# Value products of windowed attention on all four 64x64 tiles of TensorE

## The edit

Each group of four value products now uses all four 64x64 tiles of the array: besides the two heads of pair k (row half 0 to partitions 0 to 63, row half 1 to 64 to 127), the two heads of pair k + 2 go crossed over (row half 0 to partitions 64 to 127, row half 1 to 0 to 63). Each row half writes a bank of its own. PSUM has no bank more, so the two banks are the ring's next one and a third bank between them (the former bankO); the output is a member "v" of the ring, at the place in the order where the value products stand, and the separate semaphores for it go. The rows of the output projection's weights are laid out to match on the host. In the recurrence a bank of its own becomes the ring's middle bank.

```diff
@@ the layers: banks and order of the ring @@
-        bankO = f.ps("bankO", [P, BANK])
...
         GROUPS = [("t", 1, 1), ("t", 0, 1), ("p", 0, 2), ("t", 2, 1),
-                  ("t", 3, 1), ("p", 1, 2), ("u", 0, 3)]
+                  ("v", 0, 2), ("t", 3, 1), ("p", 1, 2), ("u", 0, 3),
+                  ("v", 1, 2)]
...
+        def valued(n):
+
+            return copies("v", (n - 1) % 2, (n - 1) // 2) + 1 if n > 0 else 0
+
+        def bankO(half, i):
+
+            n = group("v", half, i) % 2
+            return keep["turned"][:, n:n + 2, half * 2 * P:(half + 1) * 2 * P]
@@ TensorE, values @@
-                need(pe, o_out, 2 * i + half)
-                win = vwin[:, i % 2, :, :]
+                need(pe, t_out, copies("v", 1 - half, i - 1 + half) + 1 if i or half else 0)
+                if two_before("v", half, i):
+                    pe.wait_ge(*two_before("v", half, i))
+                win, out = vwin[:, i % 2, :, :], bankO(half, i)
                 seen = [(win[0:DH, 2, :], win[DH:P, 2, :]), (vtok[0:DH, u, 0, :], win[DH:P, 0, :]),
                         (win[0:DH, 1, :], win[DH:P, 1, :]), (win[0:DH, 0, :], vtok[DH:P, u, 1, :])]
-                for k in range(HQ):
-                    pair = half * HQ + k
+                for k in range(HP):
                     for w in range(WPB):
-                        for par in range(2):
-                            rows = slice(par * DH, (par + 1) * DH)
-                            last = pe.matmul(bankO[rows, k * P + w * WIN:k * P + (w + 1) * WIN], seen[w][par][:, pair * DH:(pair + 1) * DH],
-                                             pT[rows, pair, w * WIN:(w + 1) * WIN], start=True, stop=True, skip_group_check=True)
-                last.then_inc(av_ps, 1)
+                        for across in range(2):
+                            for par in range(2):
+                                pair = half * HQ + across * HP + k
+                                rows = slice(par * DH, (par + 1) * DH)
+                                to = (par + across) % 2 * DH
+                                last = pe.matmul(out[to:to + DH, par, k * P + w * WIN:k * P + (w + 1) * WIN], seen[w][par][:, pair * DH:(pair + 1) * DH],
+                                                 pT[rows, pair, w * WIN:(w + 1) * WIN], start=True, stop=True, skip_group_check=True)
+                last.then_inc(t_ps, 1)
@@ TensorE, output @@
-                pe.wait_ge(o_out, 2 * i + 2)
+                pe.wait_ge(t_out, max(copies("v", half, i) for half in range(2)) + 1)
@@ ScalarE, copy_o @@
-                act.wait_ge(av_ps, 2 * i + half + 1)
+                act.wait_ge(t_ps, valued(2 * i + half + 1))
...
-                act.activation(oT[:, 4 * half:4 * half + 4, :], bankO[:, :].rearrange("p (k t) -> p k t", k=4),
-                               ACT.Copy).then_inc(o_out, 1)
+                act.activation(oT[:, 4 * half:4 * half + 4, :].rearrange("p (b k) t -> p b (k t)", b=2), bankO(half, i), ACT.Copy).then_inc(t_out, 1)
@@ the recurrence @@
-        ni1 = f.ps("ni1", [P, BANK])
+        ni1 = keep["turned"][:, 1, :]
@@ build @@
-            "a0": [f.ps("a0even", [P, BANK]), f.ps("a0odd", [P, BANK])],
+            "turned": f.ps("turned", [P, 3, BANK]),
...
+        keep["a0"] = [keep["turned"][:, 0, :], keep["turned"][:, 2, :]]
@@ host layout of the output projection @@
-    o["att_wo"] = a["L0_ffn_Wo"].reshape(DEPTH, NPAIR, P, D).transpose(0, 2, 1, 3)
+    wo = a["L0_ffn_Wo"].reshape(DEPTH, 2, 2, 2, 2, DH, D)
+    wo = np.stack([wo[:, :, :, :, 0], wo[:, :, ::-1, :, 1]], 2).swapaxes(3, 4)
+    o["att_wo"] = wo.reshape(DEPTH, NPAIR, P, D).transpose(0, 2, 1, 3)
```

More of the change, by code:

```diff
@@ L464, in stage_layers @@
         rsum_done, normed = f.sem("rsum_done"), [f.sem(f"normed_by_{e}") for e in ("vector", "pool")]
-        av_ps, o_out, wo_ps, x_att = f.sem("av_ps"), f.sem("o_out"), f.sem("wo_ps"), f.sem("x_att")
+        wo_ps, x_att = f.sem("wo_ps"), f.sem("x_att")
         dev_ps, centred, squared = f.sem("dev_ps"), f.sem("centred"), f.sem("squared")
@@ L566, in _ @@
                     scales(l + 1)
-                need(sp, av_ps, 2 * (i - 1))
+                need(sp, t_ps, valued(2 * (i - 1)))
                 sp.wait_ge(v_out, NV * (i + 1))
@@ L837, in copy_p @@
                 src = copied(i, "p", half)
-                need(act, av_ps, 2 * (i - 1) + half + 1)
+                need(act, t_ps, valued(2 * (i - 1) + half + 1))
                 act.activation(pT[:, half * HQ:(half + 1) * HQ, :], src, ACT.Copy).then_inc(t_out, 1)
@@ L1127, in copy_v @@
                     dve.wait_ge(ready, 2)
-                need(dve, av_ps, 2 * (i - UNITS + 1))
+                need(dve, t_ps, valued(2 * (i - UNITS + 1)))
                 if i >= UNITS:
```

## The program it belongs to

```python
def attn_layer(x, Wqkv, qs, ksc, Wo):
    q, k, v = jnp.split(x @ Wqkv, 3, -1)
    q = l2norm(q) * qs                       # then rotary on q and k
    k = l2norm(k) * ksc
    out = local_attention(q, k, v)
    return out.transpose(0, 2, 1, 3).reshape(b, n, INNER) @ Wo

def local_attention(q, k, v):
    bk2, bv2 = (look(bk), look(bv))          # each window of 32 sees itself and the one before: 64 keys
    sim = jnp.einsum('bhwie,bhwje->bhwij', bq, bk2) * QK_SCALE
    sim = jnp.where(mask, -jnp.finfo(sim.dtype).max, sim)
    attn = jax.nn.softmax(sim, -1)
    out = jnp.einsum('bhwij,bhwje->bhwie', attn, bv2)
```

## Where the time went without the edit

| | before |
|---|---|
| median of 3 runs | 933.03 us |
| profiled execution, time | 928.71 us |
| its span on the slowest core | 926.9 us |
| TensorE busy | 806.0 us, 87% |
| VectorE busy | 771.3 us, 83% |
| ScalarE busy | 627.1 us, 68% |
| GpSimd busy | 438.5 us, 47% |
| value products (two groups), instructions | 3072 |
| granted TensorE clock, mean of the core | 0.79 |

### One profiled run, no edit

How to read it: one execution, slowest core, us unless ns; L and a number is a source line. 1 busy time by engine, 2 the same in 40 slices (tenths; PEclk the granted TensorE clock), 3 DMA queues, 4 the chain that set the end, 5 groups by cost and what they waited for, 6 DMA issues and landing times. The chain is left out here.

```text
span 926.9 us, 43776 instructions; the slowest of 8 cores (919.6 to 926.9 us)
## 1 busy us (share of the span) xinstructions
PE 806.0 (87%) x17904; PEld 667.3 (72%) x17906; DVE 771.3 (83%) x3197; ACT 627.1 (68%) x2426; POOL 438.5 (47%) x455
## 2 busy tenths in 40 slices
PE   6679899989989999999999868888888888888786
PEld 2357788878878988888888757666766767766543
DVE  7588687888798887788785279999999999999575
ACT  2148798898989999999899535555555555555343
POOL 0199999788989999989895100000000000000112
PEclk9779899999999999999999855555555555555599
DMA  5114042231413313222241010000000000000000
GB/s 157 50 40 115 26 114 70 83 90 36 116 50 101 105 37 108 75 84 84 48 128 37 2 33 4 5 4 4 5 4 4 5 5 5 4 5 5 1 0 12
DMA packets 26568, 43.10 MB, mean 46 GB/s; under 512 B 6504, under 2 KB 9600, under 8 KB 26368
## 3 DMA queue, kind: packets, MB, share of 16 engines
q1 hardware_dynamic: 26368, 40.31, 15.9%
HBM read 21.15 MB, written 0.26 MB: 23 GB/s over the span
## 5 line engine op out<-in xcount | busy, mean ns | idle before, releaser
L1807 DVE TENSOR_SCALAR sb_rec_scaled_w<-sb_keep_lru_w,sb_rec_state 128x128 f32<-128x128 f32 x1024 | 246.6, 281 | 1.5
L981 POOL TENSOR_TENSOR sb_lay_rn<-sb_lay_floor,sb_keep_power 128x8 f32<-128x8 f32 x96 | 164.4, 1712 | 7.5 <-ACT sb_lay_prob L853 6.7
L1853 DVE TENSOR_TENSOR_SCAN sb_rec_state<-sb_rec_factor,sb_rec_state 128x2 f32<-128x2 f32 x1024 | 143.8, 161 | 8.9 <-ACT sb_rec_factor L1713 5.2
L853 ACT ACTIVATE sb_lay_prob<-ps_lay_bankS,sb_lay_nmax,sb_lay_rn 128x64 f32<-128x64 f32 x384 | 150.1, 420 | 1.1 <-DVE sb_lay_nmax L1159 0.8
L592 PE MATMUL ps_lay_bankA<-sb_keep_wqkv,sb_lay_xs 128*128 128x512 f32 x432 | 136.5, 435 | 14.5 <-DVE sb_lay_rotb L1116 9.1
L989 POOL TENSOR_TENSOR sb_lay_rot<-sb_lay_rot,sb_lay_rotb 128x512 f32<-128x512 f32 x96 | 123.5, 1288 | 27.8 <-DVE sb_lay_rotb L1116 27.8
L693 PEld LDWEIGHTS ps_lay_bankO<-sb_lay_pT,sb_keep_vwin 64*64 64x64 f32 x2304 | 93.2, 135 | 12.1 <-issue 8.2
L693 PE MATMUL ps_lay_bankO<-sb_lay_pT,sb_keep_vwin 64*64 64x32 f32 x2304 | 98.9, 220 | 0.6 <-issue 0.2
L1500 PE MATMUL ps_keep_a0even<-sb_rec_factor,sb_rec_scaled_w 128*32 128x1 f32 x2040 | 72.9, 202 | 27.2 <-ACT sb_rec_factor L1713 7.0
L592 PEld LDWEIGHTS ps_lay_bankA<-sb_keep_wqkv,sb_lay_xs 128*128 128x128 f32 x432 | 74.8, 197 | 30.0 <-DVE sb_lay_rotb L1116 14.0
L1500 PE MATMUL ps_keep_a0odd<-sb_rec_factor,sb_rec_scaled_w 128*32 128x1 f32 x2048 | 73.2, 202 | 23.6 <-DVE sb_rec_scaled_w L1807 3.7
(11 more groups left out here) (349 smaller groups left out, 1971.0 us busy)
## 6 DMA issues: line engine op xcount, KB each, us to landing
sb_keep_vwin<-sb_keep_vtok SPq DMA_DIRECT2D x96, 128.0 KB
sb_keep_wraw<-att_wqkv SPq DMA_DIRECT2D x36, 256.0 KB, 5.3
sb_keep_vwin<-sb_keep_vtok SPq DMA_DIRECT2D x96, 64.0 KB
sb_lay_wo<-att_wo SPq DMA_DIRECT2D x6, 512.0 KB, 4.5
sb_lay_w<-ffn_w SPq DMA_DIRECT2D x6, 384.0 KB, 4.7
sb_keep_wraw<-moe_w SPq DMA_DIRECT2D x6, 256.0 KB, 4.1
sb_lay_w<-ffn_w SPq DMA_DIRECT2D x6, 192.0 KB, 4.3
sb_keep_scale<-att_scale SPq DMA_DIRECT2D x6, 128.0 KB, 5.5
```

Of the source, the lines that this page charges most:

```text
L853: last = act.activation(prob[:, hd, :], bankS[:, par, k * SLOTS:(k + 1) * SLOTS], ACT.Exp, bias=nmax[:, place:place + 1], scale=rn[:, i % ...
L981: pool.tensor_tensor(rn[:, i % 2, j, :], floor[:, i % 2, j, :], keep["power"][:, 0:1].broadcast_to([P, HB]), ALU.pow).then_inc(rn_done, 1)
L1807: dve.tensor_scalar(scaled_w[n][:, t % 2, :], w[:, W_HF[n], :], v[n][:, t:t + 1], None, ALU.mult).then_inc(kept_scaled[n], 1)
L1853: dve.tensor_tensor_scan(state[n][:, BEFORE:TO, t + 1], factor[n][:, :, t], state[n][:, V:TO + 1, t], 0.0, ALU.mult, ALU.add).then_inc(v_d ...
```

## Timing with the edit

The kernel now needs 1.6% less time.

The changed kernel takes 918.22 us (median of four runs, 916.41 to 924.01) against 932.12 us for the kernel before (930.73 to 933.81). The ratio is 0.9844, with a 95% interval of 0.9816 to 0.9871: 14 us faster. The ratios in this text leave out executions in which the cores of one die ran at a lower granted clock and took longer, such as the one of 924.01 us; the medians count them. The forecast was 909 us, with a range of 895 to 926.

What follows compares the result with a forecast made beforehand. The prediction took TensorE as the bound of the layers. Of a ceiling of 1.9 us per unit (46 us) it kept 1.0, 24 x 1.0 = 24 us, from 933 to 909 us, range 895 to 926.

Steps and rivals of the forecast that it cites:

- What bounds: In the transformer layers, TensorE sets the pace: busy 455.93 of 490 us, against 415.75 for ScalarE.
- The size of the relief: Value products: about 0.95 us goes from each half, 1.9 per unit, 46 us over 24 units as ceiling.
- its argument from the scores: Score matmuls on eight tiles start 12 ns apart, so four want 48 ns of issue, below the 60 of a quartet.
- What is kept, the step that missed: Of the 1.9 us saved per unit, 1.0 is kept: 24 us, from 933 to 909 us.
- both ties of the ring: Transposes' ring: fourth transpose tied to the third's copy, next unit's second to the last output copy; no size given.
- That ScalarE would get the value products sooner and gain by it: ScalarE waits 0.9 us in three units for the value products and gets them sooner.
- That ScalarE, at 17.3 us of work a unit, would be near the bound: After the change, ScalarE has about 17.3 us of work per unit in the window against 16.1 for TensorE.
- The layer norm's chain behind the first values: First values also fill the norm chain's time through VectorE and GpSimd; VectorE already stands behind the spread, 2.9 us in three units.
- The way to the slower side: Shared ring and in-order ScalarE make TensorE wait 0.3 us per unit beyond the 1.9 saved: 940 us; slower 0.08.

## Looking back

### Why the prediction was right in direction and too high in the gain

The gain exists because TensorE was the pace maker of the layers: in a plain unit (128 tokens of a layer, no new weights to load) it was busy for 17.98 of 17.98 us before the change. Main cause of the measured 14 us, and of their not being 29: four tiles cut each half of the value products from 1.98 to 1.06 us, and the ring of PSUM slots that the values joined made two transposes wait for ScalarE's copies, 12.9 and 5.2 us on one core. A kernel that leaves out half of the value products, so that TensorE has about the same relief, and keeps a bank of their own for them took 902.90 us; the changed kernel with the two copies moved forward on ScalarE took 903.86; the change itself 918.22; the kernel before 931 to 932.

- **What bounds.** The prediction took TensorE as the bound from 455.93 busy us in 490. Right.
- **The size of the relief.** It took 0.95 us from each half, 1.9 a unit, 46 us as a ceiling. A half went from 1.98 to 1.06 us, so 0.92, 1.84 a unit and 24 x 1.84 = 44 us. Right, and so was its argument from the scores, whose matmuls on eight tiles start about 12 ns apart, that four tiles run together: quartets start 0.05 to 0.06 us apart, as pairs did. The Trainium skill, "TensorEngine Tiling (Array Packing)", section Key Properties, says that different tiles can load weights and multiply in parallel; this trace agrees, with 64 instructions in 1.06 us on four tiles against 1.98 on two.
- **What is kept, the step that missed.** The prediction kept 1.0 us a unit, 24 us. A plain unit kept 0.51 to 0.53 and the program 14 us. It named both ties of the ring (the next unit's second transpose waits for the copy of the second half of the values, the fourth transpose for the copy of the third), but gave them no price of their own. They are worth 12 to 14 us: 918.22 with them, 903.86 with the copies moved ahead, ratios to the kernel before of 0.9844 and 0.9716. The 1.0 us was chosen between the ceiling and nothing, so that 918 us still lies inside the forecast's range is owed to the width of the range. The price could be read from the order on ScalarE. The copy of the second half stands behind a table load of 1.28 us and four exponentials of 0.38 us each, and ended 5.5 us after the last transposes of the probabilities. The second transpose came 5.83 us after them and needed no copy; 0.92 us earlier, and tied to it, it has to wait 0.6.
- **That ScalarE would get the value products sooner and gain by it.** True of the first half alone, and no gain for the unit. The 0.9 us in three units that ScalarE waited stood before the copy of the first half, and went. The copy of the second half, on which the greater wait hangs, starts 4.90 us after the last transposes of the probabilities, against 4.89 before: when its data are ready ScalarE is still in its table load or exponentials.
- **That ScalarE, at 17.3 us of work a unit, would be near the bound.** Only in part: what counts is when its copies come, not how much it has to do. In plain units its work is 16.6 us. Taking 0.77 us of it away from the changed kernel gave 0.36 a unit and left the wait for the values at 14.4 us, and taking the same away from the kernel with half of the products and no ring gave nothing (906.31 against 902.90 us, plain unit 16.81 against 16.85). The Trainium skill, "TensorEngine Tiling (Array Packing)", section PSUM Bottleneck, says that once tiling speeds TensorE up, the copies out of PSUM may become the bottleneck. The trace agrees in this sense: both new waits of TensorE end on such a copy. Moving the two copies forward, with no work taken from ScalarE, brought back 12 to 14 us.
- **The layer norm's chain behind the first values.** The prediction held that the first half would not give all of its gain. It takes 1.21 to 1.23 us as a rule from its start to the spread (the matmul behind it that waits for the norm), 0.15 to 0.17 more than the second half. Right, and small.
- **The way to the slower side**, ring waits greater than the relief, came only in part: in one plain unit of the changed kernel they took 0.92 of the 1.45 us that the values gave.

With two tiles at a time but all else of the change in place the kernel took 925.22 us, 6 below the kernel before. So of the 14 us about 6 come without four products at once from start to end; they go with a half of 1.79 instead of 1.98 us. The saving lies where the two pairs of tiles hand over: pairs start about 0.03 us apart there, and 0.05 to 0.06 elsewhere.

Left open: of the ceiling of 44 us, 27 to 29 are had at best in these runs (903.86 us with the copies moved, 902.90 without the ring). The unit of 16.9 us, where 17.98 - 1.84 = 16.14 would be all, is not held by ScalarE's amount of work. TensorE's wait for the norm, which is 0.1 to 0.3 us of it, and GpSimd, busy for 16.69 of 16.96 us, are left as candidates.

### What to carry to other kernels

When a faster stage joins a shared ring of buffers, price each new tie by itself: find the copy that frees the slot, and what its engine does, in its order, between the moment when the data are ready and that copy. A bound engine that gets faster turns harmless ties into waits, so these are to be judged at the new times, not the old: the same ring cost some 3 us while the values were slow and 15 when they were fast. And before giving work away, try moving the copy that others wait for ahead of work for which nobody waits; here two such moves raised the gain from 14 to 27 us.

### What the runs showed of the hardware

- A bank for each row half did not quicken pairs. Two products on diagonal tiles started 0.05 to 0.06 us apart both when they wrote two halves of the partitions of one bank and when each row half wrote a bank of its own.
- Four products on four tiles keep that same pace, 16 of them in 1.06 us. Where the work passes from one pair of tiles to the other pair, pairs start about 0.03 us apart for a short while, and a half takes 1.79 us instead of 1.99.
